# Silu attention of a four-stage block: 64 stacked rows a head, keys stacked by copies within SBUF

### Which function is being tuned?

```python
# B=8, Sq=112, HIDDEN=256, HEADS=16, HEAD_DIM=16, 375 keys a batch
q = split_heads(layernorm(x) @ Wq.T + bq)
k = split_heads(ctx @ Wk.T + bk)
v = split_heads(ctx @ Wv.T + bv)
scores = einsum('bhqd,bhkd->bhqk', q, k) * HEAD_DIM ** -0.5
scores = where(mask == 0, -1e9, scores)
out = einsum('bhqk,bhkd->bhqd', silu(scores), v)
x = x + tanh(g_xattn[0]) * (merge_heads(out) @ Wo.T)
# then: routed FFN (12 experts), softmax cross attention, gated FFN (8 experts)
```

### Which lines change?

The four rows of operands of a head are stacked: keys as high, high, low, low (4 x 16 rows) and queries as high, low, high, low, so that one matmul holds all four products of a head. Two heads fill 128 partitions. A chunk of 125 keys for four heads takes two independent matmuls of 256 columns (two heads of 128 columns each, of which 112 are used). The keys are put into that stack by sixteen copies a batch from `khl` to `ks`, both in SBUF. The queries go to DRAM once for each half of the batches and are read back into a zeroed block-diagonal tile that serves four batches. Keys are projected two batches ahead, x is loaded and normalised in halves, context and mask loads move to the GpSimd queue, and the weights of later stages are issued two a batch instead of all at once.

```diff
-        ks = sb("ks0", [128, 2, NQ, KEYS], F32R)
-        kl = sb("kl0", [128, 2, KD, KEYS], F32R)
-        q2 = sb("q2", [128, 2, NQ, B * S], F32R)
-        qd = sb("qd0", [128, 2, 2, NQ, HQ, S], F32R)
+        PAIRS, HB, WIDE = H // 2, B // 2, 128
+        khl = sb("khl0", [128, 2, 2, KD, KEYS], F32R)
+        ks = sb("ks0", [128, 2, PAIRS, KEYS], F32R)
+        qs = sb("qs0", [128, 2, KD, HB * S], F32R)
+        qd = sb("qd0", [128, 2, H, HB * S + WIDE - S], F32R)
...
+        def read_queries(eng, half, parts, landed):
+            for c in parts:
+                rows = queries_d[c // 2, :, half * HB * S:(half + 1) * HB * S].rearrange("(i a r) n -> a r i n", a=2, r=DH)
+                for a in range(2):
+                    first = 32 * c + DH * a
+                    eng.dma_start(qd[first:first + DH, half, a::2, 0:HB * S].bitcast(F32), rows[a]).then_inc(landed, 16)
+        def stack_keys(eng, b, parts, landed):
+            u = b % 2
+            for c in parts:
+                for q in range(4):
+                    eng.dma_start(ks[32 * c:32 * c + 32, u, q::4, :].bitcast(F32),
+                                  khl[32 * q:32 * q + 32, u, c % 2, :, :].bitcast(F32)).then_inc(landed, 16)
...
+                store_queries(0)
+                sp.wait_ge(kl_done, KD)
+                stack_keys(sp, 0, (0, 1), ks_in[0])
+                sp.wait_ge(queries_out, 16)
+                sp.wait_ge(qd_zero, 1)
+                read_queries(sp, 0, (0, 1), qd_in[0])
...
+                for b in range(2, B):
+                    sp.wait_ge(kl_done, KD * (b + 1))
+                    sp.wait_ge(score_done, C * (b - 1))
+                    stack_keys(sp, b, range(4), ks_in[b % 2])
...
-                pool.wait_ge(ql_copied, NQ)
-                pool.wait_ge(const_in, 16)
-                pairs(pool, spread_low)
+                load_inputs(2)
+                load_mask(1)
+                for b in range(2, B):
+                    load_mask(b)
+                    if b + 1 < B:
+                        load_inputs(b + 1)
+                    for dst, src in weights[2 * (b - 2):2 * (b - 1)]:
+                        pool.dma_start(dst, src).then_inc(m.later_in, 16)
...
-                        if c == 2 * KT - 1 and not known(b, B - 1):
-                            high_keys(b + 1, 1 - u)
-                            spread_high(b + 1, 1 - u)
+                        if c == KT and b + 2 < B:
+                            high_keys(b + 2)
...
-                    mask_chunks(b, u, 0)
-                    mask_chunks(b, u, 1)
+                    mask_chunks(b, 0)
+                    if b + 2 < B:
+                        low_keys(b + 2)
+                    mask_chunks(b, 1)
...
-                        for part in range(2):
-                            mm = pe.matmul(m.bank[c % 3][:KW, 0:4 * S], ks[:, u, g, t * KW:(t + 1) * KW],
-                                           qd[:, u, part, g, :, :], start=part == 0, stop=part == 1)
+                        for pair in (2 * g, 2 * g + 1):
+                            mm = pe.matmul(m.bank[c % 3][:KW, (pair % 2) * 2 * WIDE:(pair % 2 + 1) * 2 * WIDE],
+                                           ks[:, u, pair, t * KW:(t + 1) * KW], qd[:, b // HB, 2 * pair:2 * pair + 2, cols], start=True, stop=True)
...
+                scores(0, 0)
+                for b in range(B):
+                    scores(b, 1)
+                    if b > 0:
+                        project_out(b - 1)
+                    if b + 2 < B:
+                        project_keys(b + 2)
+                    values(b, 0)
+                    scores(b, 2)
+                    values(b, 1)
+                    if b + 1 < B:
+                        project_values(b + 1)
+                    scores(b, 3)
+                    values(b, 2)
+                    if b + 1 < B:
+                        scores(b + 1, 0)
+                    values(b, 3)
```

More of the change, by code:

```diff
@@ L62 @@
 C_ID = 0
-C_TRI = C_ID + 128
-C_HEADQ = C_TRI + S
-C_SPREAD = C_HEADQ + HQ
+C_EPS = C_ID + 128
+C_TRI = C_EPS + 1
+C_SPREAD = C_TRI + S
 C_IOTA = C_SPREAD + KD * 128
@@ L104, in hold @@
         eng.sem_inc(passed, 1)
[L107 to L115, removed]
 def known(b, value):
@@ L403, in _ @@
             def _(sp):
+                sp.dma_start(m.graw[:, 0:2], d["g_xattn"].partition_broadcast(128)).then_inc(g_in, 16)
+                sp.dma_start(m.graw[:, 2:4], d["g_ffn"].partition_broadcast(128)).then_inc(g_in, 16)
                 sp.dma_start(wk[:], d["L0_xattn_WkT"].rearrange("(k p) n -> p k n", p=128)).then_inc(wk_in, 16)
[L406 to L428, removed]
+                sp.dma_start(ctxT[:, 0, :, :], d["ctxT"][0].rearrange("(k p) n -> p k n", p=128)).then_inc(ctx_first, 16)
+                sp.dma_start(bk[:], d["bkT"]).then_inc(bqk_in, 16)
+                sp.dma_start(wv[:], d["L0_xattn_WvT"].rearrange("(k p) n -> p k n", p=128)).then_inc(wv_in, 16)
+                sp.dma_start(bv[:], d["L0_xattn_bv"].partition_broadcast(KW)).then_inc(bv_in, 16)
@@ new lines, in store_queries @@
+                def store_queries(half):
+                    sp.wait_ge(ql_copied, KD * (half + 1))
+                    cols = slice(half * HB * S, (half + 1) * HB * S)
+                    sp.dma_start(queries_d.rearrange("a (k p) n -> p (a k) n", p=128)[:, :, cols],
+                                 qs[:].rearrange("p a k n -> p (a k) n").bitcast(F32)).then_inc(queries_out, 16)
+                store_queries(0)
+                sp.wait_ge(kl_done, KD)
+                stack_keys(sp, 0, (0, 1), ks_in[0])
@@ L434, in _ @@
             def _(pool):
+                for half in range(2):
+                    pool.memset(qd[:, half, :, :].bitcast(F32), 0.0).then_inc(qd_zero, 1)
                 pool.memset(v[:], 0.0).then_inc(v_zero, 1)
-                pool.dma_start(wo[:], d["L0_xattn_WoT"].rearrange("(k p) n -> p k n", p=128)).then_inc(wo_in, 16)
[L438 to L447, removed]
@@ new lines, in _ @@
+                weights = [(dst, d[src].rearrange("(k p) n -> p k n", p=128)) for dst, src in (
+                    (m.wr[:], "L0_ffn_Wr"), (m.wk1[:], "L1_xattn_WkT"), (m.wv1[:], "L1_xattn_WvT"), (m.ws1[:], "L0_ffn_Ws1"),
+                    (m.ws2[:], "L0_ffn_Ws2"), (m.wq1[:, :, 0:D], "L1_xattn_WqT"), (m.wo1[:], "L1_xattn_WoT"))]
+                weights += [(m.const[:, C_TRI:C_END], d["const"][:, C_TRI:C_END]), (m.br[:], d["L0_ffn_br"].partition_broadcast(S)),
+                            (m.bs2[:], d["L0_ffn_bs2"].partition_broadcast(S)), (m.bs1[:], d["bs1T"])]
@@ new lines, in _ @@
+                pool.wait_ge(row_stat, B)
+                load_inputs(1)
+                load_mask(0)
+                pool.wait_ge(kl_done, KD)
+                stack_keys(pool, 0, (2, 3), m.ks0_first)
+                pool.wait_ge(queries_out, 16)
+                pool.wait_ge(qd_zero, 1)
+                read_queries(pool, 0, (2, 3), qd_first)
+                pool.dma_start(wo[:], d["L0_xattn_WoT"].rearrange("(k p) n -> p k n", p=128)).then_inc(wo_in, 16)
+                load_inputs(2)
+                load_mask(1)
@@ L469, in _ @@
-                act.dma_start(wv[:], d["L0_xattn_WvT"].rearrange("(k p) n -> p k n", p=128)).then_inc(wv_in, 16)
-                act.dma_start(m.graw[:, 0:2], d["g_xattn"].partition_broadcast(128)).then_inc(g_in, 16)
-                act.dma_start(m.graw[:, 2:4], d["g_ffn"].partition_broadcast(128)).then_inc(g_in, 16)
-                act.wait_ge(const_in, 16)
-                deviations(act, m, row_mv, row_dev)
-                act.wait_ge(bqk_in, 32)
-                def high_keys(b, u):
+                for half in range(2):
+                    ts = slice(half * HB, (half + 1) * HB)
+                    act.dma_start(m.x[:, ts, :], d["x"][ts].rearrange("b s n -> s b n")).then_inc(x_in[half], 16)
+                    if half == 0:
+                        act.dma_start(m.const[:, 0:C_TRI], d["const"][:, 0:C_TRI]).then_inc(const_in, 16)
+                        act.dma_start(wq[:], d["L0_xattn_WqT"].rearrange("(k p) n -> p k n", p=128)).then_inc(wq_in, 16)
@@ new lines, in _, with half_deviations @@
+                act.dma_start(bq[:], d["bqT"]).then_inc(bqk_in, 16)
+                act.wait_ge(g_in, 32)
+                act.activation(m.gates[:], m.graw[:], ACT.Tanh).then_inc(gates_done, 1)
+                act.activation(warm[:], m.graw[:, 0:1], ACT.Sqrt, scale=0.0).then_inc(warm_done, 1)
+                act.wait_ge(const_in, 16)
+                def half_deviations(half):
+                    act.wait_ge(row_mv, HB * (half + 1))
+                    ts = slice(HB * half, HB * (half + 1))
+                    act.activation(m.dev[:, ts], m.mv[:, ts, 1], ACT.Sqrt, bias=m.const[:S, C_EPS:C_EPS + 1]).then_inc(row_dev, 1)
@@ new lines, in half_turned, with high_queries @@
+                def half_turned(half):
+                    for t in range(HB * half, HB * (half + 1)):
+                        act.wait_ge(turned, t + 1)
```

(219 more changed lines are left out.)

106 lines of the change are left out of this document (56 added, 50 removed).

### What does the profiler show before the change?

One profiled execution on the slowest core, in us unless ns is written; L12 is line 12 of the kernel. 1 busy time (PEld: TensorE's weight loads), 2 busy tenths in 40 slices (PEclk: granted clock), 3 DMA queues, 4 the chain that ended last, 5 costly groups with the idle time before them and its releaser, 6 DMA issues. The chain is left out here.

```text
span 692.4 us, 14136 instructions
## 1 busy us (share of the span) xinstructions
PE 630.3 (91%) x4587; PEld 484.5 (70%) x4588; DVE 388.3 (56%) x1087; ACT 315.7 (46%) x864; POOL 129.3 (19%) x142
## 2 busy tenths in 40 slices
PE   3989989997989899999999989989999988987997
PEld 2556667674746799999999976668888764325775
DVE  3466888887342222222222217578889872896665
ACT  1675666664211122222222224489999863562000
POOL 2252333202053540000000017410011000400000
PEclk9999999999699999999999999999999999998999
DMA  7162222025921179777655519848978700300000
GB/s 216 48 201 49 78 63 54 23 68 200 382 69 55 60 215 294 214 207 261 233 175 175 175 39 278 214 138 167 164 138 148 153 2 0 137 1 0 21 13 20
DMA packets 63573, 89.11 MB, mean 129 GB/s; under 512 B 18862, under 2 KB 56004, under 8 KB 63268
## 3 DMA queue, kind: packets, MB, share of 16 engines
q1 hardware_dynamic: 51522, 56.93, 30.5%
q10 hardware_dynamic: 8194, 20.79, 9.5%
q0 software_dynamic: 3808, 10.78, 5.6%
HBM read 67.47 MB, written 17.94 MB: 123 GB/s over the span
## 5 line engine op out<-in xcount | busy, mean ns | idle before, releaser
L1029 PE MATMUL bank<-xgT,w 128*128 128x128 f32 x1008 | 116.6, 276 | 5.5 <-issue 5.4
L1029 PEld LDWEIGHTS bank<-xgT,w 128*128 128x128 f32 x1008 | 115.3, 192 | 9.0 <-issue 8.3
L985 ACT ACTIVATE gel_e<-bank,b 128x128 f32<-128x128 f32 x126 | 39.5, 364 | 136.6 <-PE bank L1029 136.6
L1005 DVE SCALAR_TENSOR_TENSOR act_e<-bank,b,gel_e 128x128 f32<-128x128 f32 x126 | 38.4, 347 | 95.7 <-ACT gel_e L985 95.7
L1261 ACT ACTIVATE ys<-xn,least 112x375 f32<-112x375 f32 x128 | 76.5, 601 | 1.7 <-DVE least L1343 1.4
L1343 DVE CUSTOM_DVE_ANT_0 xn<-bank,bias 112x375 f32<-112x375 f32 x128 | 65.4, 545 | 14.2 <-PE bank L1462 13.0
L539 DVE TENSOR_TENSOR attn<-attn,keep 125x448 f32<-125x448 f32 x96 | 63.7, 724 | 11.3 <-ACT attn L509 11.0
L1469 PE MATMUL bank<-const,ys 112*125 112x112 f32 x384 | 61.8, 270 | 1.7 <-ACT ys L1261 1.0
L1469 PEld LDWEIGHTS bank<-const,ys 112*125 112x125 f32 x384 | 58.9, 188 | 4.0 <-issue 1.4
L509 ACT ACTIVATE attn<-bank 125x448 f32<-125x448 f32 x96 | 45.4, 544 | 30.6 <-PE bank L637 30.5
L1037 PE MATMUL bank<-w,act_e 128*128 128x256 f32 x252 | 57.9, 379 | 0.0
(11 more groups left out here) (239 smaller groups left out, 1023.7 us busy)
## 6 DMA issues: line engine op xcount, KB each, us to landing
w<-in_L_ffn_We ACTq DMA_DIRECT2D x10, 1536.0 KB, 7.0
w<-in_L_ffn_We SPq DMA_DIRECT2D x12, 768.0 KB, 6.9
ks<-keys SPq DMA_DIRECT2D x24, 375.0 KB, 6.3
ctxT<-in_ctxT SPq DMA_DIRECT2D x16, 375.0 KB, 4.1
keys<-khl SPq DMA_DIRECT2D x8, 750.0 KB, 6.2
xg<-zeros SPq DMA_DIRECT2D x7, 512.0 KB, 8.0
qd<-queries SPq DMA_DIRECT2D x60, 56.0 KB, 7.5
w<-in_L_ffn_We SPq DMA_DIRECT2D x2, 1536.0 KB, 10.3
```

The costliest lines, as they stand in the source:

```text
L985: ins = act.activation(gel[:, c, i, :], m.bank[c][:, (2 + i) * SLOT:(3 + i) * SLOT], ACT.Gelu, bias=m.b1[:, u, HM + 2 * c + i:HM + 2 * c + ...
L1005: ins = dve.scalar_tensor_tensor(out=act_e[:, 2 * c + i, :], in0=m.bank[c][:, i * SLOT:(i + 1) * SLOT], scalar=m.b1[:, u, 2 * c + i:2 * c ...
L1029: mm = pe.matmul(m.bank[c][:, i * SLOT:(i + 1) * SLOT], m.w1[:, u, k, part * 128:(part + 1) * 128], m.xgT[:, k, :], start=k == 0, stop=k = ...
```

### How fast was the old version?

| quantity | value |
|---|---|
| median of 3 executions | 697.23 us (691.83 to 698.78) |
| profiled execution | 694.15 us, span 692.4 us |
| TensorE busy over the span | 630.3 us, 91% |
| masking multiplies, whole stage | 96, mean 664 ns (63.7 us in all) |
| Silu, whole stage | 96, mean 544 ns |
| one write to `ks` by ScalarE, one to `kl` by VectorE | 64x375, medians 570 and 608 ns |
| projection of queries, ScalarE and VectorE part | 128x448, 630 and 682 ns |
| copies `ks<-kl` | 187.5 KB, 3.0 us from issue to landing |

### What happened to the run time?

Slower: a run takes 2.4% more time than it did.

The changed kernel takes 712.67 us (median of 4 executions, 711.19 to 714.46) against 696.38 us for the kernel before: a ratio of 1.0243, 95% interval 1.0184 to 1.0302. By the medians it is about 16 us slower (17 us between the profiled spans); 11 us faster was forecast.

A forecast was written before the change was run, and what follows sets the result against it. The prediction took TensorE's order of work to pace the first stage, at 15.69 us a batch. Gains of 5 us (quicker batches), 3 us (key projection leaving the loop) and 3 us (start) sum to 11 us: 686 us, between 677 and 695.

The forecast's parts named there:

- 3 us at the start: Start of the first stage: first scores expected at about 35 to 36 us instead of 38.65, a gain of 3 us.
- 8 us in the loop: Batch loop of the first stage: 5 us over six quicker batches plus about 3 us from a key projection leaving it.
- 5 from quicker batches: First-stage loop: a batch goes from 15.7 to about 14.9 us, some 5 us over six batches.
- 3 from a key projection that moves to the start: First-stage loop: one key projection with its stall leaves the loop for the start, about 3 us more gained.
- the copies and the trip: Start: queries' trip through DRAM, behind eight key copies on each queue, replaces part of the projections; first scores 3 us earlier.
- The loop, forecast 14.9 us a batch: First-stage loop on TensorE: narrower score matmuls save 0.6 to 1 us; net of a new stall, 15.7 becomes about 14.9.
- the 185 ns of a weight load: Score matmuls on TensorE: weight loads of 185 ns hold each to about 190 to 200 ns, from near 220.
- The new stall before the second value group: Loop, between group 0 and group 1: masking of group 1 waits for the 2.69 us key projection, stalling about a microsecond.
- The strongest way to the other side: Loop key stacking: sixteen copies at 0.60 us issue, contended landing of 8 us, hold a batch to about 17 us; 705 us.
- the later weights off the path: First stage: loads of the later weights stay off the path, with no cost counted.

### Why was the prediction wrong?

**Main cause.** The change trades arithmetic for transfers and zeroing, and those came onto the path at two places. First, the first scores start at 54.3 us instead of 38.65, because TensorE waits 15.5 us for the queries to come back from DRAM; with those reads left out it started at 38.3 us. Second, in the loop it waits for stacked keys and once for the context, 14.2 us in all; with half of the key copies left out from the third batch on, the key waits vanished and the kernel took 703.8 us instead of 712.7. With that and the zeroing put later it took 693.8 us, a ratio of 1.0001 to the kernel before. Those two edits take away as much as the whole measured loss of 2.4%. TensorE still waited 11.2 us for the queries and 5.7 us for the context then, and the quicker loop made up for it.

**Which terms failed.** The forecast was 686 us, between 677 and 695, from 3 us at the start and 8 us in the loop (5 from quicker batches, 3 from a key projection that moves to the start). In the profiled executions the start cost 15.6 us, the stretch from the first scores to the stage's last projection 3.6 us, and 2.4 us came back behind the stage: 16.9 us slower. So the start was off by 18.6 us and the loop by 11.6. The arithmetic of the loop's forecast was about right: with half of the key copies left out, that stretch took 112.3 us (116.4 with the zeroing late as well) against 120.9 before. What was missing in it are the waits for transfers.

**The start, forecast 3 us earlier, was 15.6 us later.** This is the term that failed most. I had counted the copies and the trip as if transfers ran on idle engines. The queries were in DRAM at about 29.8 us. Behind the key copies, GpSimd issued its four reads at 33.0 to 34.5 us and the SP queue its four at 34.7 to 36.8; GpSimd's landed after 5.7 to 10.0 us, SP's after 12.2 to 17.4, the last at about 54. Ahead of and beside the reads there are 1.5 MB of stacked keys, 1.8 MB of the reads themselves, the context, masks and a weight, about 4.3 MB in all, and from 28 to 54 us the DMA share was 0.99 and 5.2 MB were moved, at 201 GB/s. With the reads left out the engines, as full, moved 323 GB/s from 34 to 40 us, instead of 197 with them. Holding back what the SP queue issued behind the reads changed nothing (first scores at 52.2 us, and at 52.3 with the start untouched), so that isn't the cause. How much of the landing time is due to the reads' own form and how much to the key copies ahead of them stays open, as neither was changed by itself.

**What I left out: the zeroing.** GpSimd zeroes 12.5 us of query tile and 2.8 us of value tile right at the beginning. The forecast has no term for it. Four of VectorE's normalisation multiplies, 0.41 us each before the change, took 8.12 us, the longest 4.73 us, and the last ended 0.8 us behind the zeroing (16.89 us against 16.10). In the kernel before, the only zeroing, 2.7 us of value tile, was over before x had landed. With the second and third zeroing moved behind the first transfers they took 1.38 us, the first scores came at 44.2 us, and the kernel took 704.7 us. The Trainium skill says so in SBUF — State Buffer, section Who interferes with whom: a `tensor_scalar` of VectorE can run in a mode with the port pair that it shares with GpSimd, and whichever instruction comes first holds the pair for all of its length. By that rule the multiply has to wait for the zeroing's end. The trace agrees: one multiply started at 8.77 us, inside the query zeroing, lasted 4.73 us and ended about as that did, at 13.4 to 13.5 us, while `BATCH_NORM_STATS2`, which ran beside the same zeroing from 6.42 us, kept its 1.40 us for four. In which mode the multiply ran, no run shows.

**The loop, forecast 14.9 us a batch, was 14.15 without waits.** The direction was right, the gain twice the forecast (1.5 us a batch against 0.8): I took the 185 ns of a weight load as the least distance between score matmuls. Six of them and their loads now go in 0.80 us (142.42 to 143.22), 133 ns each, although a load still shows 187 ns; before they took 1.31 us. So a group of three chunks gained 0.5 us, and a batch has four. The new stall before the second value group was forecast at about 1 us and measured 0.88.

**The strongest way to the other side had the right mechanism.** I named sixteen key copies at 0.60 us of issue and a contended landing of 8 us, and dismissed it because two such copies landed in 3.0 us. The rows now show 600 ns of issue (median), but 19.6 us for sixteen at the start, and 7.2 us to landing. Five batches in a row, from 70.21 to 156.57 us, averaged 17.3 us, near the 17 us of that reckoning; it is in part luck, as 5.9 us of it are the wait for the context. The duration of a copy was carried over from a kernel in which the DMA share in the loop was 0.13 to 0.30 (12 us stretches, 68 to 140 us); in the changed one it was 1.04 (92 to 109 us, 231 GB/s). It was an error to let a landing time stand while multiplying the key copies of a batch by four: 1.5 MB instead of 0.375. The forecast also put the later weights off the path; two of them, 1.0 and 0.5 MB, were issued at 91 and 105 us, ahead of the longest key wait, and what they add to it wasn't tested. The Trainium skill, DMA: Bandwidth & Descriptors, section Issuing engines are not separate DMA queues, says that transfers end up on the same 16 engines whoever issues them. The trace agrees: with half of the SP queue's key copies left out, a mask that GpSimd issues landed after 9.6 us instead of 11.8 (medians, 85 to 165 us).

**A smaller one: the context.** It was moved to a load that can only start when the values of the next batch are projected (issue at 67.20 us) while the keys two batches ahead need it at 72.0; it landed 10.7 us after issue, and TensorE waited 5.92 us. The key projection behind it took 4.89 us instead of 2.69. The wait was in every run of the changed loop, 3.4 to 6.7 us long, and wasn't changed by itself.

### What carries over to other kernels?

When a change replaces arithmetic by copies, count the bytes of a stage over its time first; where the DMA engines come out near full, no landing time of the old trace may stand in the sum. Look at what a long zeroing runs beside: a multiply that VectorE does in 0.41 us took 4.73 us here beside a zeroing of 6.28 us. Ask of each read what stands ahead of it on its queue: here the queries lay ready for 3 to 5 us before they were read. A gain in the steady loop that is real (1.5 us a batch here) is easily outweighed by what the first batch waits for.

### What did the runs show of the hardware that I had not expected?

- Six 128x125 weight loads recorded at 183 to 187 ns each, with fp32r matmuls of 256 columns behind them, follow at 133 ns: the recorded length of a load isn't the distance at which they can follow each other.
- A full share says little of the bytes. At shares of 1.06 and 1.09 the engines moved 167 GB/s (46 to 52 us) and 270 GB/s (54 to 60 us) in the changed kernel, and at 1.02 they moved 323 GB/s (34 to 40 us) with the first query reads left out.
- At the start the issue of a key copy stretched from 0.60 to 1.2 us (sixteen in 19.60 us, one of them 3.73 us), while those copies took 7.8 to 18.6 us to land. From 92 to 109 us, with the engines as full (1.04) but landings of 6.1 to 9.4 us, the median issue was 0.60 us again (the longest 1.94). So a full share alone doesn't stretch every issue.
- After the 15.5 us wait, and after the 5.92 us one, TensorE's work ran slower for a while: the key projection took 4.89 us against 2.69. Between 46 and 52 us, with TensorE idle since 38.8 us, the granted clock was 0.50, its 1.2 GHz level; from 60 to 75 us, at work, it was 1.00, the 2.4 GHz level; from 75 to 90 us, with the end of the 5.92 us wait, the mean was 0.77. Over the whole span it was 0.962, against 0.978 before the change.
- The second group of four normalisation multiplies took 2.17 us in the changed kernel and with the late zeroing alike, with no zeroing beside it, but with GpSimd issuing the context and mask loads (13.06 to 15.35 us in the latter run). Whether it is those that held it up wasn't tried.
